# Gating the first loads of a four-layer attention stack in three groups, with a dummy product and a later third rounding

## What was changed

Loads: behind the two sources, the first two parts of the first pair and the constants `col`, SyncE waits until the first part of the first pair has landed; then it issues the third part, the second pair and `ident`. It waits for the second pair before it issues the third, and for the third before it issues masks, rows, output weights and context. TensorE gets one product of zeros of 256 columns ahead of its first wait for the second source. ScalarE rounds the third pair (`round_w(2)`) behind the first exponentials and the next query copy, and GpSimd splits it (`split_w(2)`) behind the first normalization.

```diff
--- before.py
+++ after.py
@@ -345,10 +345,16 @@
             sp.dma_start(z_raw[:, 1], ctx_in.rearrange("b d l -> d b l")).then_inc(z_loaded[1], 16)
             load_first(1)
             sp.dma_start(col[:], cols).then_inc(col_loaded, 16)
+
+            sp.wait_ge(w_first_loaded[0], 16)
+            load_first(2)
             load_w(1)
-            load_first(2)
             sp.dma_start(ident[:], ident_in).then_inc(ident_loaded, 16)
+
+            sp.wait_ge(w_loaded[1], 16)
             load_w(2)
+
+            sp.wait_ge(w_loaded[2], 16)
             sp.dma_start(mask_in1.rearrange("p b t -> p (b t)"),
                          mask1.broadcast_to([P, B * TOK])).then_inc(mask1_loaded, 16)
             sp.dma_start(mask_in2[:].rearrange("p b t -> p (b t)"),
@@ -398,6 +404,10 @@
                 bank, before = USES[name]
                 pe.wait_ge(w_copied[bank], before + 1)
 
+
+            def stay_awake(columns):
+
+                pe.matmul(ps_s[:, 0, 0, 0:columns], zeros[:, 0:P], zeros[:, 0:columns], start=True, stop=True)
 
             def piece0(what, m):
 
@@ -412,6 +422,8 @@
                     terms = [(w, z, s) for s in range(SRC) for w, z in ((w_hi, z_hi), (w_lo, z_hi), (w_hi, z_lo))]
                     for t, (w, z, s) in enumerate(terms):
                         if m == 0 and t % 3 == 0:
+                            if s == 1 and c == 0 and what == "q":
+                                stay_awake(LEN)
                             pe.wait_ge(z_split, s + 1)
                         mm = pe.matmul(dst[:, :, at], w[:, k, (sel * CH + c) * SRC + s, :], z[:, s, :, at],
                                        start=t == 0, stop=t == len(terms) - 1)
@@ -504,7 +516,7 @@
 
             pe.wait_ge(zeros_set, 1)
             for _ in range(3):
-                pe.matmul(ps_s[:, 0, 0, :], zeros[:, 0:P], zeros, start=True, stop=True)
+                stay_awake(B * LEN)
             piece0("q", 0)
             piece0("k", 0)
             for b in range(B):
@@ -1501,9 +1513,9 @@
             copy_q0(0)
             copy_k0(0)
             round_w(1)
-            round_w(2)
             exps0(0)
             copy_q0(1)
+            round_w(2)
             copy_k0(1)
             exps0(1)
             for n in range(TAIL):
@@ -1761,9 +1773,10 @@
 
 
             split_w(1)
-            split_w(2)
             normalize(0)
             for n in range(TAIL + 2):
+                if n == 0:
+                    split_w(2)
                 normalize(n + 1)
                 if n < TAIL and UNITS0[n][1] == 1 and UNITS0[n][0] + 3 < PAIRS:
                     split_w(UNITS0[n][0] + 3)
```

## What the kernel has to compute

```python
def _L0_xattn_ref(z1ss, u1ss, Wqkv0, Wqkv1, Winj0, Winj1, Wo, bo, r_w_bias):
    ...
    for i in range(len(IDX_LIST)):
        s, e = (bounds[i], bounds[i + 1])
        h = jnp.einsum('od,bdl->bol', Wq_list[i], z1ss[:, :, s:e])
        h = h + jnp.einsum('od,bdl->bol', Wi_list[i], u1ss[:, :, s:e])
        chunks.append(h)
    w_heads = jnp.concatenate(chunks, axis=2)
    q, k, v = jnp.split(w_heads, 3, axis=1)
    ...
    rq = q + r_w_bias[None, :, :, None]
    score = jnp.einsum('bndi,bndj->bnij', rq, k) * SCALE
    prob = jax.nn.softmax(score, axis=-1)
    attn_vec = jnp.einsum('bnij,bndj->bndi', prob, v)
    ...
```

## Where the time went without the edit

| what | us |
| --- | --- |
| median of 3 runs | 255.45 (255.4 to 256.11) |
| the profiled execution, its own time | 256.72 |
| its span on the slowest core, core 5 | 254.9 |
| spans of cores 0 to 7 | 253.6, 252.5, 254.6, 253.0, 254.5, 254.9, 253.3, 252.9 |
| busy on core 5: PE, DVE, ACT, POOL | 232.1, 160.2, 148.4, 84.2 |

### Profiler output for the unedited kernel

How to read it: one execution, slowest core, us unless ns; L and a number is a source line. 1 busy time by engine, 2 the same in 40 slices (tenths; PEclk the granted TensorE clock), 3 DMA queues, 4 the chain that set the end, 5 groups by cost and what they waited for, 6 DMA issues and landing times.

```text
span 254.9 us, 5358 instructions; the slowest of 8 cores (252.5 to 254.9 us)
## 1 busy us (share of the span) xinstructions
PE 232.1 (91%) x2122; PEld 188.8 (74%) x2122; DVE 160.2 (63%) x308; ACT 148.4 (58%) x412; POOL 84.2 (33%) x76
## 2 busy tenths in 40 slices
PE   7599999999999999899999999999989999787661
PEld 2498888878888788797878788787749788655550
DVE  2238566455666453357998961837793449999943
ACT  3248476576766645326755686036659159989910
POOL 6044274744637414420300228676020301000101
PEclk9679999999999999999999999999999999999995
DMA  5999519406200000000993000000000000000000
GB/s 129 286 360 324 156 17 254 129 16 171 90 0 3 0 4 0 3 0 0 269 278 118 1 3 3 0 0 3 0 1 3 0 3 0 4 0 3 0 23 21
DMA packets 4696, 17.02 MB, mean 67 GB/s; under 512 B 704, under 2 KB 2496, under 8 KB 4032
## 3 DMA queue, kind: packets, MB, share of 16 engines
q1 hardware_dynamic: 4672, 16.68, 22.0%
HBM read 16.42 MB, written 0.26 MB: 65 GB/s over the span
## 4 chain that ended last, share of the span: by engine, by line
PE 75%; DVE 15%; ACT 4%; DMA 3%; issue 2%; SPq 0%; POOLq 0%; ACTq 0%; POOL 0%; DVEq 0%
PE ps_w L416 11%; PE ps_t L477 6%; PE ps_w L428 6%; PE ps_s L607 6%; PE ps_s L445 6%; PE ps_t L467 6%; PE ps_t L568 4%; DVE probs L1083 4%; PE ps_w L660 4%; DVE negmax L1091 3%; PE ps_w L669 3%; PE ps_s L622 3%; PE ps_s L669 3%; DMA z_raw<-ctx_dram 3%; PE ps_w L499 3%; DVE sums_inv L1098 2%
## 5 line engine op out<-in xcount | busy, mean ns | idle before, releaser
L1535 ACT ACTIVATE probs<-probs,negmax 128x128 f32<-128x128 f32 (+1 forms) x128 | 44.0, 418 | 15.4 <-DVE negmax L1091 15.1
L1702 POOL TENSOR_TENSOR probs<-probs,rsum 128x1024 f32<-128x1024 f32 (+1 forms) x16 | 29.4, 1840 | 40.2 <-DVE rsum L954 39.5
L1484 ACT ACTIVATE probs<-ps_s,negmax 128x256 f32<-128x256 f32 x64 | 29.6, 480 | 2.1 <-DVE negmax L959 1.8
L1542 ACT COPY pt<-ps_t 128x512 f32<-128x512 f32 x40 | 21.6, 582 | 13.9 <-PE ps_t L568 13.6
L1098 DVE RECIPROCAL sums_inv<-ps_s 64x128 f32<-64x128 f32 (+1 forms) x20 | 19.1, 956 | 15.3 <-PE ps_s L624 7.5
L1091 DVE TENSOR_REDUCE negmax<-probs 128x4 f32<-128x512 f32 (+1 forms) x40 | 26.6, 673 | 0.6
L416 PE MATMUL ps_w<-z_hi,w_hi 128*128 128x256 f32 x64 | 20.6, 322 | 3.4 <-DVE z_lo L980 3.0
L568 PE MATMUL ps_t<-ident,probs 128*128 128x128 f32 x160 | 21.9, 277 | 0.6 <-ACT probs L1535 0.6
L568 PEld LDWEIGHTS ps_t<-ident,probs 128*128 128x128 f32 x160 | 17.9, 141 | 4.8 <-issue 2.4
L1083 DVE SCALAR_TENSOR_TENSOR probs<-ps_s,mask_t 128x512 f32<-128x512 f32 x24 | 16.4, 683 | 6.6 <-PE ps_s L700 3.8
L1692 POOL TENSOR_TENSOR w_lo<-w_raw,w_hi 128x1024 fp32r<-128x1024 f32 x7 | 16.6, 2371 | 11.5 <-ACT w_hi L1463 11.5
(11 more groups left out here) (165 smaller groups left out, 531.6 us busy)
## 6 DMA issues: line engine op xcount, KB each, us to landing
w_raw<-w_dram SPq DMA_DIRECT2D x7, 768.0 KB, 6.6
m_w<-wm_dram SPq DMA_DIRECT2D x2, 2048.0 KB, 13.6
a_w<-wa_dram SPq DMA_DIRECT2D x2, 1024.0 KB, 10.6
row<-rows_dram SPq DMA_DIRECT2D x1, 1376.0 KB, 12.6
w_raw<-w_dram SPq DMA_DIRECT2D x3, 256.0 KB, 7.7
a_w<-wa_dram SPq DMA_DIRECT2D x1, 704.0 KB, 8.5
wo<-wo_t_dram SPq DMA_DIRECT2D x1, 512.0 KB, 13.0
z_raw<-x_dram SPq DMA_DIRECT2D x1, 256.0 KB, 2.8
```

Source lines behind the costliest of these rows:

```text
L1484: ins = nc.scalar.activation(probs[:, slot, j * LEN:(j + 1) * LEN], ps_s[:, n % 2, h, it * LEN:(it + 1) * LEN], ACT.Exp, bias=negmax[:, sl ...
L1535: ins = nc.scalar.activation(part, part, ACT.Exp, bias=negmax[:, n % 4, j:j + 1], scale=1.0)
L1702: nc.gpsimd.tensor_tensor(pv, pv, rsum[:, n % 4, first:4].unsqueeze(2).broadcast_to(list(pv.shape)), ALU.mult).then_inc(probs_ready, 1)
```

## Timing with the edit

New time over old: 1.0344, so slower.

The changed kernel takes 264.9 us (median of 4 runs, 264.19 to 265.35) against 255.78 us of the kernel before, run beside it: the ratio is 1.0344, with a 95% interval of 1.0311 to 1.0377. It is slower by 9.1 us. All ratios in this document leave out executions in which one half of the chip ran longer at a lower clock, or which lay more than 1.5% above the fastest of the same kernel, while the medians contain them, so a median and a ratio can differ a little. The profiled execution spans 259.7 to 263.2 us on the eight cores (252.5 to 254.9 before).

What follows compares the result with a forecast made beforehand. The fourth pair's weights were taken to bound every core: landing near 33.0 us plus 222.7 us behind them gives 255.7 us, 0.8 over the slowest core's 254.9. The prediction was 256.3 us, range 252.5 to 258.3.

Steps and rivals of the forecast that it cites:

- Slower, held by the fourth pair's weights: Whole kernel: the fourth pair's weights land over 1 us later and swallow the early gain; slower given 0.45.
- Arrival near 33 us: Fourth pair's weights: about 4 MB left at 17 us take some 16 us, so they land near 33 us.
- The assumed rate: Load queue ahead of the fourth pair's landing: 117 GB/s in one slow stretch, 308 as core 4 moved from 24 to 28 us.
- The issue at 20 us: Fourth pair's weights: queued behind the delayed last group, issued at about 20 us instead of 14.6.
- the sum: Whole span: arrival of the fourth pair's weights at 33.0 us plus 222.7 us left behind it, 255.7 us.
- Two gates empty the queue for some 2 us each: Load queue early in the kernel: two of the gates leave it empty for some 2 us each.
- The second source 1.5 us earlier through the first gate: Start, slowest core: holding back later weights brings the second source in by some 7 us, saving about 1.5 us of waiting.
- 2.2 us of clock through the dummy product: Start, TensorE on the slowest core: the dummy product bridges most idle time, saving about 2.2 us of low clock.
- The moved rounding and splitting change nothing by themselves: Third pair's weights on ScalarE and GpSimd: moving their rounding and splitting by itself changes nothing on the path.

## Review

### Why the prediction was right in direction and wrong in size

The prediction said 256.3 us (252.5 to 258.3), slower because the fourth pair's weights land later; it gave slower a chance of 0.45. The measured time is 264.9 us, outside that range.

Main cause of the outcome: the second and the third gate (the waits for the second and for the third pair of weights) let the load queue run nearly empty, while the fourth pair's weights sit behind everything issued before them. By 20 us a core had moved 3.16 MB on average instead of 4.26 MB, and on the slowest core the weights were rounded at 38.8 us, with ScalarE idle for 10.5 us, instead of 31.8 us. TensorE then stood still so long that its clock fell, which cost 2.2 us more. Two runs show both halves. With the second and third gate removed the kernel took 256.53 us (ratio 1.0004). With all gates kept, but 1.9 MB of bias rows and output weights issued behind the fifth pair, the ratio was 1.0001 (0.9947 to 1.0055). The changed kernel itself has 1.0344.

- **Slower, held by the fourth pair's weights: right.** The prediction took its time from this load's arrival on every core, and the chain of waits of the changed kernel goes through it, for 16.8 us. Issuing the load ahead of the last group (masks, bias rows, output weights and context) removed the wait for it and brought the ratio to 1.006; the rest went to the fifth pair's weights, which then landed too late on seven of eight cores.
- **Arrival near 33 us: the step that failed.** It was worked out as 4 MB left at 17 us, with one slow stretch of 117 GB/s and 308 GB/s after it. The holes and the slow stretch came as forecast (28, 36 and 53 GB/s in stretches of 2 us), and 3.1 MB had moved by 20 us. Behind them the slowest core did not move 308 GB/s but 166, 190, 245 and 256 in the four stretches of 4 us from 20 us on; it needed about 4.2 MB more and got them at (7.35 - 3.1) MB in 18.7 us, 227 GB/s. At 308 GB/s these bytes take 13.8 us and end near 34 us. The assumed rate is the term that was mis-sized, by some 5 us. It came from one stretch of core 4 of the kernel before, which had moved 235 in the stretch before it and moved 423 in the one behind:

```profile
20.00:24.00 4.00, 3.06 (x28) 2.97 (x30) 2.78 (x6) 2.60 (x10) 1.32 (x2) 1.00 0.98 235
...
28.00:32.00 4.00, 3.83 (x36) 3.32 (x35) 2.42 (x4) 1.82 (x9) 1.81 (x1) 1.00 1.02 423
```

  The lower rate was not the slowest core's alone. In the mean of the eight cores the changed kernel moved 194, 232, 271 and 283 GB/s in the four stretches from 20 to 36 us, where the kernel before moved 280, 269 and 291 from 20 to 32; and every core of the changed kernel waited for the fourth pair, until 35.4 to 38.8 us.
- **The issue at 20 us** was 22 us: a smaller part of the same miss.
- **The clock behind the wait** was missing from the sum, which took 222.7 us for all that follows the arrival; on the slowest core it was 263.2 - 38.76 = 224.4 us. The prediction priced the low clock at the start and not behind the new wait, where three pieces of TensorE's work that took 3.04 us before took 5.24 us.
- **Two gates empty the queue for some 2 us each: right for the changed kernel, where the second and the third do.** Either one, beside the first, costs most of the loss (ratios 1.0299 and 1.0227), so their costs do not add; with the second gate removed the third left a hole of some 6 us, at 46 to 65 GB/s. The first gate alone costs nothing that can be told (ratio 1.0004).
- **The second source 1.5 us earlier through the first gate: not so.** It was rounded at 7.75 us instead of 8.64 on core 5, but over the eight cores the mean moved only from 7.79 to 7.53 us, and without any gate it was 7.24 us in the profiled execution. Nothing shows that the gate brings it forward.
- **2.2 us of clock through the dummy product: the clock came back as forecast and the time did not change.** With the dummy product and the later rounding and splitting alone, and no gate, TensorE's granted clock from 10 to 15 us was 1.00 on seven of eight cores (on one before, with 0.50 on core 5), and the second pair's weights were rounded at 12.3 us on average instead of 13.8. The kernel took 255.85 us, ratio 0.998 with an interval that holds 1: the slowest core waits for the fourth pair at 31.35 us all the same. By the Trainium skill, TensorE: Matmul & The Clock Gate, Part 1: The HAM clock gate, "the default state is throttled, and activity releases the throttle"; the traces agree, with 1.00 granted on these seven cores, where TensorE had the extra product in its wait, and 0.50 (1.2 GHz) from 36 to 40 us on the slowest core of the changed kernel, where TensorE stood idle from 32 us on.
- **The moved rounding and splitting change nothing by themselves: not contradicted.** The same run shows it only of them and the dummy product together; a small gain of one and a small cost of the other are not told apart.

That a load's arrival is set by what stands ahead of it is argued from the counts (7.35 MB moved at the landing in the kernels before and after, 5.3 MB with the rows and output weights behind; each includes about 1 MB that was issued behind the pair) and borne out by the run with these 1.9 MB behind the fifth pair, whose ratio fell from 1.0344 to 1.0001. That run does not tell whether it is the number of bytes or the slow rows among them. The Trainium skill, DMA: Bandwidth & Descriptors, Queues, rings and completion order, has the loads of one issuing engine share one ring on each DMA engine, consumed in ring order. The runs agree with an order within each ring, with the flight of the same 768 KB at 16.8 us behind the full group and 11.7 us behind the shorter one.

Open: why the cores moved so little behind the holes, the slowest one 166 to 256 GB/s with its DMA engines 87 to 103% busy. What the traces show is which load it was at first: from 20.2 to 28.8 us core 5 moved the bias rows, at 843 ns per packet of 11,008 bytes in the mean, and over the eight cores such a packet took 729 ns in the mean, against 586 in the kernel before, where the fastest core had 416. No run isolated the reason.

### What to carry to other kernels

Before holding a load back, add up the bytes that the next needed load stands behind, and when each is needed. A gate on a queue that is a bottleneck later can cost more than the stretch it empties: here 1.1 MB was missing by 20 us, and the kernel took 9.1 us longer. Two gates here did not cost twice what one did, and a gate behind which other loads were still under way cost nothing that can be told. Order is the other handle: with what is first read at 101 us issued behind what is needed at 30, the same gates cost nothing against the kernel before. That order without the gates was not run. And when a faster start leaves the time unchanged, look for the next wait on the same core before calling the idea wrong: here the clock was up on seven of eight cores, and the slowest core waited for the fourth pair's load all the same.

### What the runs showed of the hardware

- With one product of zeros of 256 columns in TensorE's wait for the second source the granted clock from 10 to 15 us was 1.00 on seven of eight cores (on six in the changed kernel); without it, on one of eight. These are single executions, and the runs with the product also round the third pair later.
- Cores moved data at very different rates at the same time: in the kernel before, from 16 to 20 us, core 5 moved 364 GB/s and core 4 117, core 3 370 and core 2 79. The Trainium skill, HBM Reference, Specifications (TRN2), says that the two cores of a pair share one domain's bandwidth, about 716 GB/s; these sums, 481 and 449 GB/s, lie below that, and no run here shows whether these cores are such pairs or whether the pair is the reason.
- In one execution of the kernel before, the 768 KB of a pair of heads took 9.8 us at most on core 5 and up to 17.2 us on core 4.
- The packets of 11,008 bytes in which the bias rows came took 416 to 821 ns in the mean of a core in the kernel before, and 503 to 954 in the changed kernel.
- On core 5 of the changed kernel the fourth pair landed after 104 of the 128 packets of the next load and 44 of the 128 of the one behind that had ended.
